# A mixer, MLP and routed-experts layer: a tile list in two parts with an early fetch, another order on VectorE at the batch border, and no negated output weights

## The chip, the cores and the metric

The kernel runs on one core of one Trainium2 chip. The metric is the device time of the whole kernel in microseconds (us), as the median of several runs; one execution more was taken with the profiler, and its trace is what all rows here come from. A core has five engines with a queue of instructions each: TensorE (PE, with its weight loads as PEld), VectorE (DVE), ScalarE (ACT), GpSimd (POOL) and SyncE (SP), and engines signal each other by semaphores. Each of them can put transfers on the DMA engines.

## What is computed

Sixteen sequences of 512 tokens with 256 channels go through one layer. In short, with `mod` giving six vectors per sequence:

```
h  = layernorm(x) * (1 + ca) + sa
xn = layernorm(h) * ln1_g + ln1_b
attn = windowed_attention(xn) @ W_O + b_O          (16 heads, window 64)
g  = sigmoid(xn @ W_ug[:, 128:] + b_g)
y  = scan(A, xn @ (B_w + W_u) + b_u) @ C_w         (state s = A*s + input)
x1 = h + g * attn + (1 - g) * y
x2 = x + ga * (x1 + gelu(layernorm(x1) @ W1 + b1) @ W2 + b2)
h2 = layernorm(x2) * (1 + cb) + sb
out = x2 + gb * (the two best of 8 experts for each token of h2, weighted by a softmax)
```

Each expert is a gated two-layer network with 512 hidden units. The third stage's work depends on the data: which tokens go to which expert is known only when the router has seen them.

## The kernel before, in words

Three stages follow each other, each a block of one program per engine; a block ends when all engines have ended it. Products are made to nearly float32 by splitting both operands into a high and a low float16 half and adding three products (`hi_lo_products`, lines 131 to 133).

**The mixer** (`mixer`, up to line 1160) takes a batch (one sequence) per turn; batch 0 and batch 15 are written out, the others are a loop. In a turn TensorE makes the projections (`project`), then runs over eight windows in a pipeline: scores by query, their maxima on VectorE (L1011), scores by key with the shift that VectorE copies out (`w_shift`, L1035), Exp on ScalarE, and the values. The step numbers s in the code are the pipeline's. At the end it makes four output tiles of 128 tokens (`outputs`, L757 to L775): `y`, the scan's output times C, in one half of a PSUM bank, and `att` in the other, which is the attention's output times W_O, plus b_O, **minus** `y`, by three more products with negated weights `w["nc"]`. So x1 = h + y + gate * att needs one fused operation for the gate and one for the sum on VectorE (`mix_tokens`, L980 and L983; the gate is half of one plus tanh), and one addition of `hres`, a copy of the modulated rows h, on GpSimd (L1146). Between the tiles TensorE transposes the next batch's rows, and after them it makes the next batch's keys (`project_keys`).

At the border of two batches the order on the queues matters. SyncE spreads the keys into their padded places (`spread_keys`, L543: four transfers for the high half, four for the low), stores x1 in between (L590), and copies h to `hres` (L559). VectorE makes the low keys (`low_keys`, L990), then at the head of its turn the moments of the following batch's input and the first three steps of an inverse root (`layer_norms` parts 0 and 1, L917 to L96); GpSimd finishes that root (L103 to L114), ScalarE normalises (L847), GpSimd modulates (`modulate`, L1121 and L1124), and VectorE at step 2 takes the moments of the result. The moments of x1 of the batch before are taken at step 1 (`x1_stats`) and their means at step 2.

**The MLP** (`mlp`) runs over the batches too. It also routes: three turns behind, `choose` and `place` on VectorE give each token its two places in a queue of rows per expert, and GpSimd sends the token's number and weight there (`send`, eight indirect transfers per batch, L1627). After the loop the last three batches are still to be placed; then `Plan.make` on VectorE builds the list of 71 tiles of 256 rows, each with its expert and its first row, from the final counts. The block ends when all sends have landed.

**The experts** (`experts`) run over the 71 tiles. SyncE loads a tile's queue entries (`load`), GpSimd gathers the rows (two transfers, L1985), SyncE transposes them (`turn`, two transfers, L1845), TensorE makes the up products of the tile and the down products of the one before, ScalarE and VectorE work between, and GpSimd adds the result to the output by two indirect transfers (`scatter`, L1995). Entries are loaded four tiles ahead, rows are gathered three ahead and turned two ahead, in six slots. Nothing of that starts before the block does.

## Time and profile before

| | us |
|---|---|
| median of 3 runs (1856.45 to 1861.79) | 1861.08 |
| the profiled execution | 1862.49 |
| its span, first to last instruction | 1860.7 |
| TensorE busy in it | 1670.6 (90%) |
| VectorE busy | 1369.1 (74%) |
| GpSimd busy | 1047.0 (56%) |
| ScalarE busy | 937.5 (50%) |

In a time line a row gives the start, the time taken, the engine, the line of the kernel, the operation, output and inputs, how many are merged, and in brackets how long the engine had been idle before and what released it. Matmuls are pipelined: the start of one to the start of the next is what it costs, not its own duration. An engine with a q behind its name (SPq) is the queue that issues transfers. In windows, PEclk is the granted clock as a share of the higher level, 2.4 GHz; 0.50 is the lower one, 1.2 GHz.

### The profile page before, as it was taken

What the parts mean: (1) busy time and instruction counts of PE and PEld (TensorE: products, weight loads), DVE (VectorE), ACT (ScalarE), POOL (GpSimd) and SP (SyncE); (2) the same over time, 40 slices, a digit from 0 to 9 for tenths busy, and PEclk for the clock granted to TensorE, in tenths of its full rate; (3) what the DMA queues carried; (4) which work ended last, traced back from release to release, by engine and by line L of the source; (5) the groups of instructions that cost most, each with busy time, mean ns of one, the idle gap of its engine ahead of it and who ended that gap; (6) DMA issues with size and microseconds to landing.
All of it is one profiled execution on the core that took longest, in us unless ns stands there. A gap on an engine that the chain in (4) does not pass through costs nothing. (4 is left out here: it accounts for less than half of the span.)

```text
span 1860.7 us, 64252 instructions
## 1 busy us (share of the span) xinstructions
PE 1670.6 (90%) x22568; PEld 1289.1 (69%) x22569; DVE 1369.1 (74%) x3166; ACT 937.5 (50%) x1756; POOL 1047.0 (56%) x1330
## 2 busy tenths in 40 slices
PE   4889999999999999889999999916999999999997
PEld 2666666666766666656666666615888888888886
DVE  7778878878777878658898888963666666666665
ACT  3345545545555555445565556603555555555553
POOL 5443333333333333335888888863666666666664
PEclk7899999999999999999999999967999999999998
DMA  5333333333333332335445545414876777766774
GB/s 161 93 96 96 97 96 97 96 96 96 96 96 96 96 96 79 90 109 176 151 149 161 143 131 152 137 40 103 133 131 129 131 134 131 135 127 127 133 127 70
DMA packets 248428, 215.57 MB, mean 116 GB/s; under 512 B 116149, under 2 KB 225144, under 8 KB 248113
## 3 DMA queue, kind: packets, MB, share of 16 engines
q1 hardware_dynamic: 194480, 138.35, 29.1%
q0 software_dynamic: 35904, 55.99, 16.3%
q10 hardware_dynamic: 17856, 18.37, 2.9%
q8 instruction: 161, 2.64, 0.6%
q14 instruction: 27, 0.21, 0.1%
HBM read 108.61 MB, written 62.12 MB: 92 GB/s over the span
## 5 line engine op out<-in xcount | busy, mean ns | idle before, releaser
L1995 POOL DMA_INDIRECT out<-experts_y,experts_entry x142 | 231.4, 1630 | 153.1 <-DVE experts_y L1971 118.2
L885 ACT ACTIVATE mixer_prob<-mixer_sc 128x1024 f32<-128x1024 f32 x128 | 131.0, 1024 | 186.1 <-PE mixer_sc L720 186.1
L1914 ACT ACTIVATE experts_g<-experts_pg,x_b 128x256 f32<-128x256 f32 x284 | 119.3, 471 | 204.3 <-PE experts_pv L133 204.2
L1936 DVE TENSOR_SCALAR experts_v<-experts_v 128x512 f32<-128x512 f32 x142 | 64.3, 453 | 189.0 <-ACT experts_v L1914 189.0
L131 PE MATMUL experts_pg<-experts_xT,x_w 128*128 128x256 f16 x568 | 155.7, 274 | 39.4 <-DMA experts_xT<-experts_rows 32.6
L1985 POOL DMA_INDIRECT experts_rows<-scratch_xs,experts_entry x142 | 153.0, 1078 | 66.3 <-issue 41.8
L1011 DVE TENSOR_REDUCE w_mx<-mixer_sc 128x8 bf16<-128x1024 f32 x128 | 156.1, 1219 | 40.1 <-PE mixer_sc L692 39.9
L1627 POOL DMA_INDIRECT scratch_queue<-mlp_entry,mlp_slot x128 | 154.7, 1209 | 42.1 <-issue 36.5
L1140 POOL TENSOR_TENSOR mixer_oTl<-mixer_on,mixer_oTh 128x128 f16<-128x128 f32 x128 | 54.3, 433 | 187.8 <-ACT mixer_oTh L895 187.4
L131 PE MATMUL experts_py<-x_w,experts_hh 128*128 x568 | 155.4, 274 | 2.0 <-DVE experts_hl L1948 2.0
L133 PE MATMUL experts_py<-x_w,experts_hl 128*128 x568 | 155.5, 274 | 0.0
L132 PE MATMUL experts_pg<-experts_xT,x_w 128*128 128x256 f16 x568 | 155.4, 274 | 0.0
L133 PE MATMUL experts_pg<-experts_xT,x_w 128*128 128x256 f16 x568 | 155.4, 274 | 0.0
L132 PE MATMUL experts_py<-x_w,experts_hh 128*128 x568 | 155.4, 274 | 0.0
L132 PE MATMUL experts_pv<-experts_xT,x_w 128*128 128x256 f16 x568 | 155.1, 273 | 0.0
L131 PE MATMUL experts_pv<-experts_xT,x_w 128*128 128x256 f16 x568 | 155.1, 273 | 0.0
L133 PE MATMUL experts_pv<-experts_xT,x_w 128*128 128x256 f16 x568 | 155.1, 273 | 0.0
L131 PE MATMUL mlp_po<-w_w_hi,mlp_hidh 128*128 128x256 f16 x512 | 139.6, 273 | 0.3 <-DVE mlp_hidl L1582 0.2
L133 PE MATMUL mlp_po<-w_w_hi,mlp_hidl 128*128 128x256 f16 x512 | 139.6, 273 | 0.0
L132 PE MATMUL mlp_po<-w_w_lo,mlp_hidh 128*128 128x256 f16 x512 | 139.5, 273 | 0.0
L720 PE MATMUL mixer_sc<-mixer_Qh,w_Kz 64*128 64x128 f16 x2048 | 135.1, 220 | 2.3 <-issue 2.3
L1914 ACT ACTIVATE experts_v<-experts_pv,x_b 128x256 f32<-128x256 f32 x284 | 119.4, 480 | 0.0
(368 smaller groups left out, 5368.8 us busy)
## 6 DMA issues: line engine op xcount, KB each, us to landing
w_V<-w_V SPq DMA_DIRECT2D x48, 256.0 KB, 4.5
w_Kz<-mixer_Kt SPq DMA_DIRECT2D x128, 64.0 KB, 2.4
mixer_hres<-mixer_h SPq DMA_DIRECT2D x16, 512.0 KB, 3.2
scratch_xs<-scratch_mod SPq DMA_DIRECT2D x64, 128.0 KB, 4.6
scratch_x<-w_x SPq DMA_DIRECT2D x16, 512.0 KB, 2.8
scratch_n<-w_x SPq DMA_DIRECT2D x32, 256.0 KB, 2.2
w_nrm<-scratch_n SPq DMA_DIRECT2D x16, 512.0 KB, 5.1
mlp_stage<-in_x_w SPq DMA_DIRECT2D x16, 512.0 KB, 4.1
```

Source lines behind the costliest of these rows:

```text
L131: pe.matmul(out, lhs[0], rhs[0], start=start, stop=False)
L132: pe.matmul(out, lhs[0], rhs[1], start=False, stop=False)
L133: return pe.matmul(out, lhs[1], rhs[0], start=False, stop=stop)
L720: last = pe.matmul(sc[:, 2 + h, at:at + P], Kz[half_rows(h), j, i, c, keys], queries(q, h, c, n), start=False, stop=(c + j == 2 and i == 1))
L885: act.activation(prob[:, n % 2, :].rearrange("p (c j) -> p c j", c=2), sc[:, 2:4, :], ACT.Exp, scale=SCALE).then_inc(exped.sem, 1)
L1011: dve.tensor_reduce(mx[:, s % 2, :].rearrange("p (h r) -> p h r", h=2)[:, :, 0:4], sc[:, 0:2, :].rearrange("p h (j k) -> p h j k", j=4), A ...
L1140: pool.tensor_tensor(oTl[:, :, tok], on[:, n % 4, :, :], oTh[:, :, tok], ALU.subtract).then_inc(oT_lo.sem, 1)
L1627: pool.indirect_dma_start(out=scratch["queue"], out_offset=bass.IndirectOffsetOnAxis(ap=slot[:, q, 2 * t + k:2 * t + k + 1], axis=0), in_= ...
L1914: act.activation(dst[:, q, f * ROWS:(f + 1) * ROWS], bank[:, q, f * ROWS:(f + 1) * ROWS], fn, bias=x["b1"][:, bass.ds(e, 1), bias + 2 * q ...
L1936: dve.tensor_scalar(v[:, q, :], v[:, q, :], -8.0, 10.0, ALU.max, ALU.min).then_inc(v_cut.sem, 1)
L1985: pool.indirect_dma_start(out=rows[:, s, t, :], out_offset=None, in_=scratch["xs"], in_offset=bass.IndirectOffsetOnAxis(ap=entry[:, s, t, ...
L1995: pool.indirect_dma_start(out=out, out_offset=bass.IndirectOffsetOnAxis(ap=entry[:, s, t, 0:1].bitcast(I32), axis=0), in_=y[:, s % 2, t, : ...
```

## The change

Three parts go together. The output tile `att` no longer subtracts `y` on TensorE; `w["nc"]` and its preparation are gone. GpSimd turns the tanh into the gate itself (two operations per batch); VectorE makes gate * att into a new tile `share` and (gate - 1) * y into `mix`; GpSimd adds `share` to `hres` and subtracts `mix`, eight operations per batch for four. On VectorE the statistics of the batch after next are taken at the end of a turn, ahead of the low keys, and those of x1 a step earlier. And the tile list is made in two parts: from the counts of the first 13 batches the first six tiles, which hold only full tiles, and the rest in the experts' block; the first four tiles' entries, three tiles' rows and two tiles' transposes are fetched in the MLP's block, in buffers that now outlive it (the MLP's own tiles lie in them while they are not needed), while the sends of the last two batches move into the experts' block, ahead of all else on GpSimd.

```diff
@@ mixer, TensorE: outputs
-                hi_lo_products(pe, att, [sth[:, tok], stl[:, tok]], [a[:, 0, :] for a in w["nc"]], False, False)
                 pe.matmul(att, w["ones"][:], w["bo3"][:], start=False, stop=True).then_inc(out_mm.sem, 1)
...
@@ mixer, VectorE: mix_tokens and body
                 if t == 0:
-                    dve.wait_ge(gate_sb.sem, gate_sb.at(b, 2))
+                    dve.wait_ge(opened.sem, opened.at(b, 2))
+                    dve.wait_ge(x1_sb.sem, x1_sb.at(b, 0))
                 dve.wait_ge(out_mm.sem, out_mm.at(b, t + 1))
-                dve.scalar_tensor_tensor(out=mix[:, t, :], in0=mix[:, t, :], scalar=1.0, in1=out_bank[t][:, 0:D],
-                                         op0=ALU.add, op1=ALU.mult).then_inc(gated.sem, 1)
+                dve.tensor_tensor(share[:, t, :], out_bank[t][:, 0:D], mix[:, t, :], ALU.mult).then_inc(gated.sem, 1)
                 dve.wait_ge(gated.sem, gated.at(b, t + 1))
-                dve.scalar_tensor_tensor(out=mix[:, t, :], in0=mix[:, t, :], scalar=0.5,
-                                         in1=out_bank[t][:, D:], op0=ALU.mult, op1=ALU.add
-                                         ).then_inc(mixed.sem, 1)
+                dve.scalar_tensor_tensor(out=mix[:, t, :], in0=mix[:, t, :], scalar=-1.0, in1=out_bank[t][:, D:],
+                                         op0=ALU.add, op1=ALU.mult).then_inc(mixed.sem, 1)
...
-                if not last:
-                    layer_norms(dve, b + 1, 0)
-                    layer_norms(dve, b + 1, 1)
+                if first:
+                    layer_norms(dve, 1, 0)
+                    layer_norms(dve, 1, 1)
...
-                    start.negate(dve)
+                if not first:
+                    x1_stats(dve, b - 1)
                 for s in steps:
...
                         if s == 1:
-                            x1_stats(dve, b - 1)
-                        if s == 2:
                             x1_mean(dve, b - 1)
...
                 mix_tokens(b, 3)
+                if not last and not (isinstance(b, int) and b == NB - 2):
+                    layer_norms(dve, b + 2, 0)
+                    layer_norms(dve, b + 2, 1)
                 if not last:
                     low_keys(b + 1)
@@ mixer, GpSimd: body
                 pool.tensor_tensor(stl[:], st[:], sth[:], ALU.subtract).then_inc(st_lo.sem, 1)
+                for u in range(2):
+                    wait_alone(pool, gate_sb.sem, gate_sb.at(b, u + 1), pool_passed)
+                    pool.tensor_scalar(mix[:, 2 * u:2 * u + 2, :], mix[:, 2 * u:2 * u + 2, :], 0.5, 0.5, ALU.mult,
+                                       ALU.add).then_inc(opened.sem, 1)
                 inverse_deviation(NB if last else b + 1, 1)
...
                 for t in range(TT):
+                    pool.wait_ge(gated.sem, gated.at(b, t + 1))
+                    pool.tensor_tensor(x1[:, t, :], share[:, t, :], hres[:, t, :], ALU.add).then_inc(x1_sb.sem, 1)
+                    pool.wait_ge(x1_sb.sem, x1_sb.at(b, 2 * t + 1))
                     pool.wait_ge(mixed.sem, mixed.at(b, t + 1))
-                    pool.tensor_tensor(x1[:, t, :], mix[:, t, :], hres[:, t, :], ALU.add).then_inc(x1_sb.sem, 1)
+                    pool.tensor_tensor(x1[:, t, :], x1[:, t, :], mix[:, t, :], ALU.subtract).then_inc(x1_sb.sem, 1)
@@ mlp, SyncE after its loop
+            sp.wait_ge(tiles.planned.sem, PLANNED_EARLY)
+            sp.wait_ge(sent.sem, 16 * 2 * TT * (NB - 3))
+            for s in range(LEAD + 1):
+                ahead.load(sp, s, s)
+            for s in range(2):
+                wait_alone(sp, ahead.row_in[s].sem, 16 * RT, sp_passed)
+                ahead.turn(sp, s)
@@ mlp, VectorE after its loop
             place(NB - 3, 1)
+            tiles.make_early(dve)
...
             place(NB - 1, 3)
-            tiles.make(dve)
@@ mlp, GpSimd after its loop
-            for q, a in enumerate((NB - 3, NB - 2, NB - 1)):
-                send(a, q + 1)
-            pool.wait_ge(sent.sem, 16 * 2 * TT * NB)
+            placed(NB - 3)
+            ahead.send(pool, 1, (0, 1), ahead.sent_late)
+            wait_alone(pool, row_out.sem, row_out.at(NB - 3, 0), pool_passed)
+            for s in range(LEAD):
+                wait_alone(pool, ahead.entry_in[s].sem, 16, pool_passed)
+                ahead.gather(pool, s, (NB - 3) * L)
+            ahead.send(pool, 1, (2, 3), ahead.sent_late)
@@ Plan
+    def make_early(self, dve):
+
+        dve.wait_ge(self.made.sem, 5)
+        self.count(dve, self.early[:], 0, self.full[:])
+        self.step(dve, dve.tensor_tensor_scan(self.cum[:], self.ones[:], self.full[:], 0.0, ALU.mult, ALU.add))
+        self.find(dve, 0, EARLY, self.full, 0.0)
...
@@ experts: every engine after its first six tiles; SyncE; VectorE; GpSimd
+            eng.wait_ge(tiles.planned.sem, PLANNED)
...
             def load(tile, i, s):
-                r = row_of(sp, tile)
+                if isinstance(tile, int) and tile == EARLY:
+                    sp.wait_ge(tiles.planned.sem, PLANNED)
+                    sp.wait_ge(ahead.sent_late.sem, 16 * 2 * TT * 3)
                 sp.wait_ge(added[s].sem, added[s].at(i, 0))
...
-            for s in range(LEAD + 1):
-                load(s, 0, s)
-            turn(0, 0, 0)
-            turn(1, 0, 1)
             loop(sp, body)
...
+            tiles.make(dve)
...
             loop(dve, body)
...
-            for s in range(LEAD):
-                gather(s, 0, s)
+            for q in (2, 3):
+                ahead.send(pool, q, range(TT), ahead.sent_late)
             loop(pool, body)
```

The early list is 15 small steps behind the placing (`count` 4, the scan, `find` 10; one copy of the counts is taken in the last turn of the loop), the other list 21. `ahead` is an object of the new class `Lead`: its `load`, `turn`, `gather` and `send` issue the same transfers as the functions of these names before, in its own buffers.

## Rows read from the trace of the kernel before

**Rows 1.** Stages by window: mixer, the hole, experts (busy us, granted clock, DMA)

```profile
0.00:801.56 801.56, 711.32 (x14192) 519.78 (x14194) 624.85 (x1381) 386.50 (x644) 318.91 (x722) 0.97 0.36 97
...
1213.31:1273.20 59.89, 5.46 (x105) 4.69 (x105) 27.14 (x115) 4.47 (x7) 35.50 (x37) 0.55 0.27 64
1273.20:1860.74 587.54, 567.94 (x5112) 497.59 (x5112) 366.15 (x639) 303.98 (x711) 376.82 (x276) 0.99 0.68 124
```

**Rows 2.** Time line, TensorE, an output tile's negated products and what follows

```profile
457.01 0.27 PE L131 MATMUL mixer_pm<-w_nc_hi,mixer_sth 128*128 128x256 f16 x1
...
457.34 0.27 PE L775 MATMUL mixer_pm<-w_bo,w_ones 128*128 128x256 bf16 x1
```

**Rows 3.** Time line and source lines, the mixer's tail on VectorE, GpSimd

```profile
459.57 0.96 DVE L1017 RECIPROCAL mixer_rden<-mixer_pj 128x128 f32<-128x128 f32 x1 [1.05 <-PE mixer_pj L744]
461.27 0.48 POOL L1140 TENSOR_TENSOR mixer_oTl<-mixer_on,mixer_oTh 128x128 f16<-128x128 f32 x1 [2.99 <-ACT mixer_oTh L895]
488.14 0.20 POOL L103 TENSOR_TENSOR mixer_nt<-mixer_rs 128x8 f32<-128x8 f32 x1 [3.77 <-DVE mixer_rs L96]
...
L1146 POOL TENSOR_TENSOR w_x<-mixer_mix,mixer_hres x64: 721/726/1174, 86.6 to 799.3; 128x256 f32<-128x256 f32 x64
L1638 POOL TENSOR_TENSOR mlp_xb<-mlp_xb,mlp_ga x64: 717/732/1643, 823.4 to 1215.4; 128x256 f32<-128x256 f32 x64
```

**Rows 4.** Time line, SyncE's queue, VectorE at a batch border

```profile
470.71 0.42 SPq L590 DMA_DIRECT2D scratch_x<-w_x  x1
...
475.16 0.54 SPq L559 DMA_DIRECT2D mixer_hres<-mixer_h  x1
...
467.72 1.39 DVE L917 BATCH_NORM_STATS2 mixer_stats<-mixer_x 128x6 f32<-128x256 f32 x4
```

**Rows 5.** Time line, end of the mixer: GpSimd's last low half, TensorE's next product

```profile
795.69 0.43 POOL L1140 TENSOR_TENSOR mixer_oTl<-mixer_on,mixer_oTh 128x128 f16<-128x128 f32 x1 [3.01 <-ACT mixer_oTh L895]
...
801.56 0.52 PE L1313 MATMUL mlp_pj<-w_identf,w_nrm 128*128 128x128 f32 x3 [3.27 <-PEq L412]
```

**Rows 6.** Waits in the mixer (total, times, longest), and windows around one

```profile
PE mixer_sc L708 <- DVE w_shift L1035: 39.0, 42, 3.3
POOL mixer_h L1121 <- DMA mixer_hres<-mixer_h: 30.7, 11, 3.1
...
482.95:484.87 1.92, 0.00 (x0) 0.00 (x1) 1.58 (x6) 0.00 (x0) 1.41 (x2) 1.00 0.00 0
484.87:488.40 3.53, 3.53 (x78) 3.18 (x82) 3.05 (x10) 1.21 (x2) 0.20 (x1) 0.53 0.31 69
```

**Rows 7.** Time line, VectorE in the hole: after a placing, and two planning steps

```profile
1219.49 1.40 DVE L1474 BATCH_NORM_STATS2 mlp_stats<-mlp_x 128x6 f32<-128x256 f32 x4
...
1242.05 0.17 DVE L1696 TENSOR_TENSOR plan_cnt<-w_base,plan_start 128x8 f32<-128x8 f32 x1
...
1243.12 0.24 DVE L1702 TENSOR_SCALAR plan_tile<-plan_tile,plan_cum 1x71 f32<-1x71 f32 x1
```

**Rows 8.** Time line, GpSimd in the hole: first and last of 24 sends

```profile
1220.27 1.00 POOL L1627 DMA_INDIRECT scratch_queue<-mlp_entry,mlp_slot  x1 [2.12 <-DVE mlp_ids L1555]
...
1253.13 0.96 POOL L1627 DMA_INDIRECT scratch_queue<-mlp_entry,mlp_slot  x1 [0.30 <-issue]
```

**Rows 9.** Time line, experts' start; DMA of 1286 to 1294 (40 slices, tenths)

```profile
1257.98 3.85 SPq L1837 DMA_DIRECT2D experts_entry<-scratch_queue  x4
...
1260.66 1.00 POOL L1985 DMA_INDIRECT experts_rows<-scratch_xs,experts_entry  x1 [6.57 <-DMA experts_entry<-scratch_queue]
1273.20 0.39 PE L131 MATMUL experts_pg<-experts_xT,x_w 128*128 128x256 f16 x1 [32.63 <-DMA experts_xT<-experts_rows]
1280.88 0.43 DVE L1936 TENSOR_SCALAR experts_v<-experts_v 128x512 f32<-128x512 f32 x1 [32.90 <-ACT experts_v L1914]
1296.84 0.27 PE L131 MATMUL experts_pg<-experts_xT,x_w 128*128 128x256 f16 x1
...
DMA  0000000006994676478999895777210000000000
```

More of the change, by code:

```diff
@@ L1163, with mlp @@
 POOLED = (0, 1, 2, 3)
-def mlp(nc, din, w, x_w, scratch, out, NB, keep, capacity):
+def mlp(nc, din, w, x_w, scratch, out, NB, keep, capacity, ahead):
     assert NB <= 2 * E
@@ L1190, in mlp @@
         rows = m.sb("rows", [P, TT, 2, D], F16)
-        entry = m.sb("entry", [P, SENDS, TT, 2, 2])
+        entry, slot, tiles = ahead.sends, ahead.slot, ahead.tiles
         gap = m.sb("gap", [P, TT])
@@ L1574, in body @@
                     place(b - 3)
+                if last:
+                    tiles.note(dve)
                 if behind >= 1:
@@ L1647, in body @@
                 if behind >= 3:
-                    send(b - 3)
+                    placed(b - 3)
+                    ahead.send(pool, 0, range(TT), sent)
                 residual(b)
@@ new lines, in constants, with step, note, find @@
+        pool.memset(self.used[:], 0.0).then_inc(self.made.sem, 1)
+    def step(self, dve, ins):
+        ins.then_inc(self.planned.sem, 1)
+        self.steps += 1
+        dve.wait_ge(self.planned.sem, self.steps)
+    def note(self, dve):
+        self.step(dve, dve.tensor_copy(self.early[:], self.keep["base"][:]))
+    def find(self, dve, lo, hi, per, fill):
+        n = hi - lo
+        tile, ex, before, first = (ap[:, lo:hi] for ap in (self.tile, self.ex, self.before, self.first))
+        ge, gn = self.ge[:, lo:hi, :], self.gn[:, lo:hi, :]
+        per_expert = lambda ap: ap[0:1, :].unsqueeze(1).to_broadcast([1, n, E])
+        step = lambda ins: self.step(dve, ins)
+        step(dve.tensor_tensor(ge, tile.unsqueeze(2).to_broadcast([1, n, E]), per_expert(self.cum), ALU.is_ge))
+        step(dve.tensor_reduce(ex, ge, AX.X, ALU.add))
+        step(dve.tensor_tensor(gn, ge, per_expert(per), ALU.mult))
+        step(dve.tensor_reduce(before, gn, AX.X, ALU.add))
+        step(dve.tensor_tensor(first, tile, before, ALU.subtract))
+        step(dve.tensor_scalar(first, first, fill, float(ROWS), ALU.add, ALU.mult))
+        step(dve.scalar_tensor_tensor(out=first, in0=ex, scalar=float(self.capacity), in1=first, op0=ALU.mult,
+                                      op1=ALU.add))
+        step(dve.tensor_scalar(ex, ex, float(E - 1), None, ALU.min))
+        step(dve.tensor_copy(self.keep["tiles"][:, 0, lo:hi], ex))
+        step(dve.tensor_copy(self.keep["tiles"][:, 1, lo:hi], first))
@@ new lines, in count @@
+    def count(self, dve, rows, more, out):
+        shift = ROWS.bit_length() - 1
+        self.step(dve, dve.tensor_tensor(self.cnt[:], rows, self.start[:], ALU.subtract))
+        self.step(dve, dve.tensor_scalar(self.cnti[:], self.cnt[:], float(more), None, ALU.add))
+        self.step(dve, dve.tensor_scalar(self.cnti[:], self.cnti[:], shift, None, ALU.logical_shift_right))
+        self.step(dve, dve.tensor_copy(out, self.cnti[:]))
+    def make_early(self, dve):
[3 more added lines that the diff above has]
+        self.find(dve, 0, EARLY, self.full, 0.0)
@@ new lines, in make @@
+    def make(self, dve):
+        used = self.used[:, 0:E]
+        step = lambda ins: self.step(dve, ins)
+        step(dve.tensor_tensor(self.left[:], self.cum[:], self.full[:], ALU.subtract))
+        step(dve.tensor_scalar(self.left[:], self.left[:], -1.0, float(EARLY), ALU.mult, ALU.add))
+        step(dve.scalar_tensor_tensor(out=used, in0=self.left[:], scalar=0.0, in1=self.full[:], op0=ALU.max, op1=ALU.min))
+        self.count(dve, self.keep["base"][:], ROWS - 1, self.whole[:])
+        step(dve.tensor_tensor(self.left[:], self.whole[:], used, ALU.subtract))
+        step(dve.tensor_tensor(self.skip[:], self.whole[:], self.used[:, 1:E + 1], ALU.subtract))
+        step(dve.tensor_tensor_scan(self.cum[:], self.ones[:], self.left[:], 0.0, ALU.mult, ALU.add))
+        late = self.tile[:, EARLY:]
+        step(dve.tensor_scalar(late, late, self.cum[0:1, E - 1:E], None, ALU.min))
+        self.find(dve, EARLY, self.n_tiles, self.skip, self.used[0:1, 0:1])
@@ L1778, in experts @@
         m = Memory(nc, ctx, "experts_")
[L1779 to L1782 removed]
+        entry, rows, xT, tiles = ahead.entry, ahead.rows, ahead.xT, ahead.tiles
+        entry_in, row_in, turned = ahead.entry_in, ahead.row_in, ahead.turned
         g = m.sb("g", [P, 2, 2 * ROWS])
@@ L1983, in gather @@
                 wait_alone(pool, entry_in[s].sem, entry_in[s].at(i + 1, 0), passed)
-                for t in range(RT):
-                    pool.indirect_dma_start(
-                        out=rows[:, s, t, :], out_offset=None, in_=scratch["xs"],
-                        in_offset=bass.IndirectOffsetOnAxis(ap=entry[:, s, t, 0:1].bitcast(I32), axis=0)
-                    ).then_inc(row_in[s].sem, 16)
+                ahead.gather(pool, s)
             def scatter(tile, i, s):
```

156 lines of the change are left out of this document (76 added, 80 removed).

## The prediction

> **What bounds the kernel now.** I read the stages by window first, then who waits for whom, and last the time lines of the two places that the change touches. The windows show TensorE nearly full everywhere and one hole [rows 1]: in the mixer TensorE is busy 711 of 802 us, in the experts 568 of 588 us, and in the 59.9 us between the MLP's last product and the experts' first one it works 5.5 us. So a product removed from a full stage is time saved, and the hole is mostly time that could be saved.
>
> **Part 1: the negated products.** Each of the four output tiles of a batch loses three products with the negated weights. They run back to back: from the first of the three to the one behind them is 0.33 us, 0.109 us each [rows 2]. Twelve per batch are 1.31 us. Not all of it stays. The last output tile needs the last window's low half, which is made by the chain VectorE, ScalarE, GpSimd: from the reciprocal's start at 459.57 to the end of GpSimd's piece at 461.75 are 2.18 us [rows 3], and about 0.1 us more for the two signals at its ends. Between the values product that starts this chain and the last tile TensorE has two output tiles: 26 products of 0.109 us (2.83 us) before, 20 (2.18 us) after, beginning some 0.07 us ahead of the reciprocal. So the cover is gone and TensorE waits about 0.2 us. Bounds: 0 and 0.5 us, the spread of such short waits. I keep 1.1 us per batch.
>
> In exchange, GpSimd gets work. The two scalings of the gates (128x512) come after the low half of the states, where GpSimd next waits 3.77 us for VectorE's second seeds [rows 3]; a 128x512 operation at twice the 128x256 price is 1.45 us, two are 2.9 us, inside that wait. The sum of the outputs is now two operations per tile where there was one: eight at the median of 0.73 us with about 0.04 us between them [rows 3], 6.2 us from 461.4 (the last low half, 0.3 us sooner), so they end at 467.6. Behind them SyncE's queue has the store of that sum, issued at 470.71, then the low keys' spread, then the copy of the modulated rows at 475.16 [rows 4]. With everything 1.1 us earlier the store could go at 469.6: two us of room, no cost. VectorE keeps its count: a product and a fused operation for two fused operations, four times.
>
> In the last batch no next batch covers this. GpSimd starts the eight operations after the piece that begins at 795.69 [rows 5], 0.3 us earlier than before, and ends at 801.9; before, the last addition began at 799.3 and ended at 800.0 [rows 3]. The MLP's first product, at 801.56 [rows 5], follows 1.9 us later. Mixer: 15 times 1.1 is 16.5, less 1.9: **14.6 us**.
>
> A rule bears on GpSimd's price. The row shows a median of 0.73 us and a longest of 1.17 us for the same addition, and 1.64 us for another one of that size [rows 3]. The Trainium skill ("SBUF — State Buffer", Who interferes with whom) says that a VectorE instruction with two SBUF inputs takes the port pair from a GpSimd one that reads SBUF, for its whole length. By it, only the addition that meets VectorE's split of the transposed rows is slow, since the new product and fused operation take one input from PSUM; the sum stays as it is.
>
> **Part 2: VectorE's order at the border.** The first half of the next statistics (four moments, 1.39 us, and their seeds, some 2.6 us in all [rows 4]) moves from the head of a batch to the tail of the one before, ahead of the low keys; the moments of the summed rows move from step 1 to ahead of step 0, the means from step 2 to step 1. The low keys wait in the new order and end about 1 us later. What waits for them is SyncE, whose queue has the store of 470.71 ahead of them [rows 4], and the first scores, behind all projections on TensorE; both are covered. The input of two batches ahead is loaded well before the tail, so the earlier wait for it is free. What could be gained: TensorE waits 39.0 us in 42 pieces for the shift that VectorE writes [rows 6], and the longest piece of nearly each batch, 1.92 us in the one shown [rows 6], is at step 2, where VectorE waits for GpSimd's modulated rows. In 11 of 14 batches GpSimd in turn waits for the copy that SyncE issues at 475.16 [rows 4, 6], and that does not move. I take **0**; the ends are 0 and the whole, 14 times 1.9, 27 us. After that wait the granted clock is sometimes at the lower level for 3.5 us (0.53 in that stretch [rows 6]), some 1.7 us each.
>
> **Part 3: the tile list in two parts.** VectorE's tail runs without a pause and now has 15 more small steps before the last two batches are placed. They stand behind the placing that ends at 1219.5 [rows 7], so the early list is there at 1222.7. Five such steps took from 1242.05 to 1243.12, 0.214 us each [rows 7]: 3.2 us, and the last placing ends at 1245.3 instead of 1242.05. Before, 16 steps of planning and GpSimd's last sends, to 1254.1, came behind it [rows 7, 8]; now the block can end there. GpSimd has 8 sends and 6 gathers in that time, at the pitch of the sends, 0.96 and 0.30 us between, 1.26 us [rows 8]. Four sends from 1220.27 end at 1225.3; the first entry is issued at some 1223.7 and its gather can start 2.7 us later (1257.98 to 1260.66 before [rows 9]), at 1226.4; ten more end at 1239, covered. From that gather's start to the first product were 12.5 us before [rows 9]: the first tile is turned at 1239, the second at some 1241.5, covered by 4 us.
>
> After the end of a block the first product came 1.2 us later at 801.56; the experts read a tile's number first, for which I add 0.7 us, an estimate. First product at **1247.2 instead of 1273.20** [rows 9]. The main list's 21 steps now open the experts on VectorE: the 16 took 5.93 us (1242.05 [rows 7] to 32.90 us ahead of 1280.88 [rows 9]), five more make 7.0 us, to 1253.5. VectorE was first needed 7.68 us after the first product [rows 9], at 1254.9: covered.
>
> The late sends are not. GpSimd's first work in the experts is 16 sends, 20.2 us from 1246.5, so the gather of the fourth tile starts at 1266.9. A gather with its transposes takes 5.1 us (the traffic of the gather and the transposes issued at 1286.6 to 1288.3 had ended by 1292.0 [rows 9]) plus 0.2 and at most 5.4 for the transposes: 10.7 us; in the crowded start before, 12.5 us. The fourth tile is turned at 1277.6 to 1279.4. TensorE would reach it 23.64 us after its start (1273.20 to 1296.84 [rows 9]), at 1270.8. It waits 6.8 us, then runs at the lower clock for a while, 1.7 us as after the shorter wait [rows 6]. I take the steady 10.7, as few gathers are in flight: the fourth tile comes 1296.84 less 1277.6, 19.2 us, less 1.7: **17.5 us** earlier. Later tiles have slack: the sixth's entry waits for the late sends only, and each tile gives GpSimd 8 us for 6 us of issues. Ends: 12 us (12.5 us gather, two clock stretches, a slow start of 2 us) and 26 us (no wait).
>
> **Sum.** 14.6 + 0 + 17.5 = 32.1 us. The profiled execution took 1862.5 us (span 1860.7), so 1830.4; the median of the runs is 1.4 us below that execution, and the forecast is **1829.0 us**.
>
> **Rivals.**
> (a) The fourth tile is not late, because the sends or the fetch go faster than priced: 8.5 us more, 1820.5 us. For it: the room of the late sends is a sum of sixteen prices; against it: the pitch of the sends is very steady [rows 8]. Chance 0.13.
> (b) The border of two batches gives: the step-2 wait goes, 27 us, with some five clock stretches of 1.7 us: 1829 less 35, 1794 us. For it: three batches of 14 waited for the normalised rows, not for the copy; against it: the other eleven [rows 6]. Chance 0.07.
> (c) The mixer keeps nothing, because the last output tile and its chain set its pace: 16.5 us less gain, 1845.5 us. Against it: TensorE has no pause there before the change. Chance 0.11.
> (d) Slower: GpSimd's eight operations are held off by VectorE at the tail of each batch. At 1.64 us each [rows 3], 13.4 us, they end at 474.8, SyncE's queue is 5.2 us late and with it the spread keys and the copied rows: 14 times 5.2 is 73 us, 1902 us. It decides from 2.3 us per batch (32.1 over 14), when they end at 471.9, that is at 1.3 us per operation. Against it: a median of 0.73 us over 64 [rows 3]. Chance 0.05.
>
> **Numbers.** The forecast itself has 0.64. The range reaches from 1812 (case a, with the 1.31 us kept whole and some luck in the clock) to 1846 (case c); it leaves out b, d and the far ends, about 0.17. About 0.3%, 5.6 us, is what a measurement can tell from no change. Faster takes in the forecast, a, b and c; slower is d's greater part; the rest is the same.
>
> **What would show it.** Right: no negated products; about 46 us per batch with the 1.9 us wait of step 2 still there; a first expert product some 26 us sooner after the MLP's last one, and one pause of 5 to 9 us at the fourth tile. Wrong: a new wait of the first scores for the spread keys (d), no step-2 wait (b), pauses ahead of the last output tile (c), or no pause at the fourth tile (a).

## The result, and the profile after

The changed kernel took 1849.5 us (median of 20 runs, 1843.1 to 1855.81) beside 1856.89 us for the kernel before (20 runs, 1850.76 to 1863.9): a ratio of 0.9965, 95% interval 0.9951 to 0.9978, some 6.5 us faster. The forecast was 1829.0 us with a range of 1812 to 1846. The profiled execution after took 1848.96 us (span 1847.2), at its own median; that of before lay 5.6 us above the new median of before, so the two traces differ by 13.5 us of span.

The stages by window, after (columns as in [rows 1]; the stretches are the mixer, the MLP, the hole, the first three tiles with the wait of the fourth, and the experts from the fourth tile on):

```profile
0.00:801.15 801.15, 687.04 (x14001) 496.43 (x14002) 627.34 (x1379) 388.06 (x644) 381.28 (x818) 0.97 0.36 97
801.15:1213.53 412.38, 386.54 (x3160) 267.35 (x3160) 350.11 (x1033) 242.51 (x394) 314.25 (x299) 0.99 0.50 148
1213.53:1247.59 34.06, 5.47 (x106) 4.70 (x105) 25.48 (x120) 4.47 (x7) 19.66 (x20) 0.58 0.44 109
1247.59:1279.89 32.30, 23.86 (x192) 19.90 (x193) 19.08 (x40) 14.02 (x31) 22.72 (x22) 0.87 0.42 60
1279.89:1847.20 567.31, 548.20 (x4920) 478.42 (x4920) 351.92 (x615) 289.52 (x680) 372.12 (x272) 0.99 0.68 125
```

TensorE is busy 24 us less in the mixer (687 for 711 [rows 1]), and the mixer is 0.4 us shorter. The hole shrank from 59.9 to 34.1 us. From the MLP's last product to the fourth tile it is 66.4 us instead of 83.5 (1213.31 to 1296.84 [rows 9]): 17.2 us gained. From there to the end it is 567.3 us instead of 563.9, and the MLP took 0.6 us more: 0.4 + 17.2 - 0.6 - 3.4 = 13.6. So the third part came nearly as forecast, and most of the miss is the mixer: 14.2 us of the 18.6 between the forecast sum of 32.1 and the 13.5 of the traces. Where TensorE waits there, after (total us, times, longest):

```profile
PE mixer_sc L707 <- DVE w_shift L1031: 49.0, 40, 3.3
PE mixer_pj L134 <- issue: 7.1, 13, 0.9
PE mixer_sc L707 <- DMA w_Kz<-mixer_Kt: 6.2, 4, 2.1
PE mixer_sc L719 <- issue: 5.8, 8, 1.4
PE mixer_pv L737 <- DMA w_V<-w_V: 5.6, 11, 1.0
```

The wait for the shift has grown from 39.0 to 49.0 us [rows 6], and one for V's moves is new. The time line of one border of two batches, after:

```profile
471.15 0.45 SPq L589 DMA_DIRECT2D scratch_x<-w_x  x1
...
474.74 0.54 SPq L558 DMA_DIRECT2D mixer_hres<-mixer_h  x1
...
480.11 2.36 POOL L1124 TENSOR_TENSOR mixer_h<-w_nrm,mixer_shsc 128x1024 f32<-128x1024 f32 x1 [5.25 <-DMA mixer_hres<-mixer_h]
...
484.94 1.41 DVE L915 BATCH_NORM_STATS2 mixer_stats<-mixer_h 128x6 f32<-128x256 f32 x4 [3.02 <-POOL mixer_h L1127]
...
486.53 0.39 PE L707 MATMUL mixer_sc<-w_twoI,w_maskq 64*128 64x512 bf16 x2 [2.74 <-DVE w_shift L1031]
```

The chain of step 2 is read from top to bottom: the copy to hres, GpSimd's h (written over the rows that the copy reads, so GpSimd waits for it to land), VectorE's moments, the shift, TensorE. I count from the first product of the keys in that turn (463.71 before, 464.45 after). The copy is issued at +10.3 us; before it was +11.45 [rows 4]. So SyncE issues it sooner, as the prediction had it. But GpSimd starts h at +15.7 where it started at +14.7, in this row of the time line before:

```profile
478.45 2.36 POOL L1121 TENSOR_TENSOR mixer_h<-w_nrm,mixer_shsc 128x1024 f32<-128x1024 f32 x1 [2.91 <-DMA mixer_hres<-mixer_h]
```

The copy takes 5.4 us from issue to use instead of 3.3. It is so all through the mixer: GpSimd's idle time before h went from 30.7 us in 11 batches [rows 6] to 76.1 in 14,

```profile
POOL mixer_h L1124 <- DMA mixer_hres<-mixer_h: 76.1, 14, 6.3
```

and the copy's median time from issue to landing (last column of the DMA issues of the mixer) was, before,

```profile
mixer_hres<-mixer_h SPq DMA_DIRECT2D x15, 512.0 KB, 3.2
```

and is, after,

```profile
mixer_hres<-mixer_h SPq DMA_DIRECT2D x15, 512.0 KB, 5.5
```

What lies beside it is seen in the DMA of a short window, 475.5 to 477.5, after (queue: packets, MB, share of 16 engines):

```profile
q1 hardware_dynamic: 176, 0.57, 77.8%
q8 instruction: 1, 0.02, 5.1%
```

One packet of the instruction queue: 16384 bytes, 1.63 us long, just as the copy's packets begin. It is a load of code, on one of the 16 DMA engines. There are nine of them in each turn of the mixer's loop, before and after. In the kernel before the one near the copy starts at +9.6 us and has ended long before the copy; after, it starts at +11.3.

That it is one engine shows in the copy's landing: it raises its semaphore 16 times, and in each of the 14 turns after, 15 of the 16 come 2.8 to 3.2 us behind the issue; the sixteenth comes at 5.3 to 6.2 in 13 turns and at 3.7 in the other. Before, ten of 14 turns have all 16 by 3.24 us, and in the latest, which has them by 4.04, they come together, from 3.63 on (worked out from the records of the semaphore).

### The profile page after: what moved, and what is told of

It reads as the page before. It is cut to its first block and busy times, and to the rows that moved or that the text cites. A ratio compares the mean times of both kernels' runs of the same rounds, so it can differ in the third digit from the quotient of the medians.

```text
span 1847.2 us, 64091 instructions
## 1 busy us (share of the span) xinstructions
PE 1651.1 (89%) x22376; PEld 1266.8 (69%) x22377; DVE 1373.9 (74%) x3185; ACT 938.6 (51%) x1756; POOL 1110.0 (60%) x1428
## 5 line engine op out<-in xcount | busy, mean ns | idle before, releaser
L2070 POOL DMA_INDIRECT out<-experts_y,lead_entry x142 | 232.5, 1638 | 151.7 <-DVE experts_y L2048 118.1
L1802 POOL DMA_INDIRECT lead_rows<-scratch_xs,lead_entry x142 | 153.5, 1081 | 50.3 <-issue 42.7
L1811 POOL DMA_INDIRECT scratch_queue<-lead_sends,lead_slot x128 | 153.4, 1198 | 43.5 <-issue 33.0
L134 PE MATMUL experts_pg<-lead_xT,x_w 128*128 128x256 f16 x568 | 156.4, 275 | 18.3 <-issue 8.9
L136 PE MATMUL experts_pg<-lead_xT,x_w 128*128 128x256 f16 x568 | 156.0, 275 | 0.0
L135 PE MATMUL experts_pg<-lead_xT,x_w 128*128 128x256 f16 x568 | 156.0, 275 | 0.0
L134 PE MATMUL experts_pv<-lead_xT,x_w 128*128 128x256 f16 x568 | 155.7, 274 | 0.0
L135 PE MATMUL experts_pv<-lead_xT,x_w 128*128 128x256 f16 x568 | 155.7, 274 | 0.0
L136 PE MATMUL experts_pv<-lead_xT,x_w 128*128 128x256 f16 x568 | 155.6, 274 | 0.0
L134 PE MATMUL mlp_po<-w_w_hi,lead_rows 128*128 128x256 f16 x512 | 139.6, 273 | 0.3 <-DVE lead_rows L1599 0.2
L136 PE MATMUL mlp_po<-w_w_hi,lead_rows 128*128 128x256 f16 x512 | 139.6, 273 | 0.0
L135 PE MATMUL mlp_po<-w_w_lo,lead_rows 128*128 128x256 f16 x512 | 139.5, 273 | 0.0
```

What stands on the lines that cost most here:

```text
L134: pe.matmul(out, lhs[0], rhs[0], start=start, stop=False)
L135: pe.matmul(out, lhs[0], rhs[1], start=False, stop=False)
L136: return pe.matmul(out, lhs[1], rhs[0], start=False, stop=stop)
L1802: pool.indirect_dma_start(out=self.rows[:, s, t, :], out_offset=None, in_=self.scratch["xs"][0:n_rows, :] if n_rows else self.scratch["xs" ...
L1811: pool.indirect_dma_start(out=self.scratch["queue"], out_offset=bass.IndirectOffsetOnAxis(ap=self.slot[:, q, 2 * t + k:2 * t + k + 1], axi ...
L2070: pool.indirect_dma_start(out=out, out_offset=bass.IndirectOffsetOnAxis(ap=entry[:, s, t, 0:1].bitcast(I32), axis=0), in_=y[:, s % 2, t, : ...
```

## The experiments

Theory A is that this load holds up the copy: one of the 16 engines serves its eight packets of the copy only when the load is through, and the copy has landed when its last engine has. The sixteen signals above already speak for it. Theory B is that the copy is late because x1's store and the moves of V lie closer to it now; C, that the load is another engine's than TensorE's and has nothing to do with the products left out.

One remark on the texts below: the figures they give for GpSimd's start of h (+18.3, +17.0, +16.63) are those of the second of its two operations on h, 2.4 us behind the first; their differences hold. The sixteenth signal, in the first of them at about +15.1, comes at +15.8 in the median of the turns.

The runs were made on three chips. The kernel before takes 1858.44 us on the first (the runs with 26, 64, 100 and 206 waits) and 1866.46 and 1866.16 us on the two others. The expected times start from the first, so for the other runs the ratio to the kernel before is what can be compared; I give its 95% interval in brackets.

**Moving the code, nothing else (three runs).** TensorE is idle from 15 to 25 us, so instructions put there cost little there (26 of them moved the second batch's keys by 0.1 us, 206 by 2.8), and push all later code of this engine on. Two calls make one instruction; 52, 128 and 200 of them make the 26, 64 and 100 of the texts.

```diff
             start.modulation(pe)
+            for _ in range(52):
+                pe.wait_ge(start.c_made.sem, 3)
             pe.wait_ge(start.made.sem, 1)
             transpose_x(0)
```

> The changed kernel with 26 more waits on TensorE, on a semaphore long since raised, in its idle time of 15 to 25 us ahead of the first transposes: the same work, but all of TensorE's later code stands 26 instructions further on. Theory A (a code load): in the changed kernel a 16 KB packet of the instruction queue starts 11.3 us after the first product of the keys, on one of the 16 DMA engines, just ahead of the copy of h to hres; 15 of the copy's 16 semaphore writes come 12.8 to 13.05 us after that product and the last one only at about 15.1, so that GpSimd starts h at +18.3 us (batch medians; kernel before +17.0) and TensorE waits 2.75 us instead of 1.95 in step 2. If the load is TensorE's, it goes to about +9.8 here (kernel before +9.6), the copy lands at about +13, GpSimd starts h at +16 to +16.5, the step-2 wait falls to 1 us or less, and the kernel takes 1849.5 less 14 x (0.8 to 1.5), that is 1828 to 1838 us. Theory B (the copy is late because x1's store and the moves of V now lie closer to it): landing, wait and time stay, 1847 to 1852 us. Theory C (the load is another engine's): it stays at +11.3, and so does the time.

1825.99 us, ratio to the kernel before 0.9827 (0.981 to 0.9843), that is 32.1 us of the 1858.44 it takes beside it. The load sits at +9.3 to +9.8 in most turns, and the lines of this run that answer to those above are

```profile
PE mixer_sc L707 <- DVE w_shift L1033: 38.0, 37, 3.3
```

```profile
POOL mixer_h L1126 <- DMA mixer_hres<-mixer_h: 59.1, 14, 4.8
```

```profile
mixer_hres<-mixer_h SPq DMA_DIRECT2D x15, 512.0 KB, 3.2
```

The copy lands in 3.2 us again, and some 24 us come back for the same work. B and C fall: store, moves and work are the same, and the load moves with TensorE's code. From the keys to the end of the step-2 wait it is 21.05 us in the mean of 14 turns where the changed kernel has 22.25, 17 us in all. The rest is not worked out; the granted clock is part of it (a median of 0.966 over the changed kernel's runs, 0.970 over the four faster ones here). The trace is the slowest of the five executions (1835.81 us), and its mixer is only 15.7 us shorter; with 64 waits it is 23.1 us shorter. Of the expectation two figures were off: the step-2 wait is 1.9 us, as in the kernel before, not 1 us or less, and the time is 2 us below the expected 1828 to 1838.

> The same with 64 waits. Theory A: the load goes to about +8 us, beside x1's store and ahead of the low keys; the copy of h lands at about +13 and the time is 1828 to 1838 us, unless the low keys' own transfers become late by it (a wait for them in step 1 of up to 1.5 us in some batches, then 1838 to 1848). Theory B and C: 1847 to 1852 us.

1826.09 us (0.9825, 0.9808 to 0.9841), the load at +7.4 to +7.9 in most turns, no more waits for the low keys than before; again 2 us below the expected range.

> The same with 100 waits. Theory A: the load goes to about +5 us, beside the high keys, with nothing of the copy of h near it, and the next load, now at +18.9, goes to about +15, into the end of the moves of V; the time is 1826 to 1838 us. Theory B and C: 1847 to 1852 us.

1827.0 us (0.9834, 0.9818 to 0.9851), though the load is at +7.3 to +8.3 and not at +5. Any place off the copy will do.

**The same in the kernel before (two runs).**

> The kernel before with 206 more waits on TensorE in the same idle time, which is 50 instructions short of a whole 256 and so moves the load that starts at +9.6 us to about +12.4, where the copy of h lies in this kernel (its packets run from +12.65 to +14.1). Theory A: the copy lands about 1 to 1.7 us later, the step-2 wait grows from 1.95 to 3 to 3.6 us, and the kernel takes 1857 + 14 x (1 to 1.7), that is 1871 to 1881 us (the waits themselves may cost up to 2 us at the start). Theory B and C: 1855 to 1860 us.

1862.58 us, ratio 1.0026 (1.0014 to 1.0037), 4 us slower. The aim was missed: the load went to +14.2 to +15.7, behind the copy. That is a look at the kernel with no load near the copy at all, and GpSimd then never waits for it, but for ScalarE's normalised rows:

```profile
POOL mixer_h L1123 <- ACT w_nrm L849: 33.0, 14, 2.4
```

So in the kernel before the copy's landing was worth 0.5 us a turn at most, since the normalised rows let it start at +14.2 anyway. Why it is 4 us slower stays open: the start is part of it (the second batch's keys begin 2.8 us later), but in its trace the mixer as a whole is 4.8 us shorter than before.

> The kernel before with 222 waits in TensorE's idle time at the start: the 206 of the earlier run brought the load that starts at +9.6 us to +14.7, behind the copy of h (aim missed by 2 us); 16 more should bring it to about +12.3 to +13, amid the copy's packets (+12.65 to +14.1). Theory A: one of the copy's 16 engines is then held up by 1 to 1.5 us, the copy lands that much later than the +14.1 of the kernel before, the step-2 wait grows from 1.95 to about 3 us, and the time is 4 us (the run with 206) plus 14 x 1 to 1.5 above the kernel before: 18 to 25 us slower. Rival: what made the changed kernel's copy late is peculiar to that kernel, and this one is 3 to 6 us slower, as with 206 waits.

1891.27 us beside 1866.16 on this chip, ratio 1.0127 (1.0097 to 1.0156), 24 us slower than the kernel before where 206 instructions made 4: sixteen more that do nothing. The load starts at +10.9 to +12.1 in most turns, and

```profile
POOL mixer_h L1123 <- DMA mixer_hres<-mixer_h: 61.2, 15, 5.2
```

```profile
mixer_hres<-mixer_h SPq DMA_DIRECT2D x15, 512.0 KB, 5.5
```

That is the changed kernel's 5.5 us, made in the old kernel by the place of its code alone, and again by one of 16 signals. The stretch from the keys to the end of the step-2 wait is 1.3 us longer than before (22.34 for 21.03), 18 us in 14 turns; another 4 us are the later start. Turn by turn the packets tell the same (us from the copy's issue; worked out from the records of single packets):

```
kernel        copy issued at   load from, to      copy's first packet   GpSimd starts h
before            475.16       -1.85, -0.57            +1.19                +3.29
after             474.74       +0.95, +2.57            +1.19                +5.38
after              95.61       +1.41, +2.41            +1.19                +6.17
after             333.86       +0.38, +1.43            +1.19                +3.81
after, 26         465.87       -1.82, -0.55            +1.19                +3.32
before, 222       493.75       +0.95, +2.66            +1.20                +5.45
before, 222       738.18       +3.29, +4.30            +1.20                +4.39
```

In 13 of the 14 turns after, the load starts between +0.9 and +1.4 and GpSimd between +5.4 and +6.3; in the one turn where it starts at +0.38 the copy is nearly on time. An estimate of the size: 128 packets of 4096 bytes are eight per engine, each of 0.16 us alone and some 0.3 us beside V's moves, as the records of 474.74 have them; behind a load that ends at +2.57 eight such packets end at +3.9 to +5.0. The copy landed at +5.30.

The Trainium skill ("Runtime: NRT & Kernel Launch", Instruction fetch mechanics) has code refilled in blocks of 16 KiB, 256 instructions, by a DMA queue of the sequencer's own, with a cost that is mostly hidden. The size agrees with the 16384 bytes here, and the block with the 206 instructions, which moved the load later, as 50 fewer would, and not earlier. Mostly hidden it is for TensorE, but not wholly. In the mixer (60 to 760 us) of all 14 traces, every pause of TensorE over 0.15 us that ends on nothing the profile shows ("issue") ends 1.2 to 1.7 us behind the end of a load: 26 pauses, 12.3 us in all, before, and 27, 17.6 us, after, beside 131 loads in each; of random moments 11% would lie so. That TensorE waits for its code there is inferred from this timing; no run tested it. For the transfer beside the load the runs show 2 us a turn.

**The parts one by one (three runs).** Without the first and second part:

> The kernel before with the third part alone (two-part tile list, early fetch); in the mixer nothing is changed, TensorE's code there included. By the prediction's term the border gives 17.5 us (ends 12 and 26), so 1858 less 17.5: 1840 us (1832 to 1846). A rival: the part's own cost in the MLP block (its shared buffers, the longer list) eats half of it, 1848 to 1852 us.

1850.1 us beside 1866.46, ratio 0.9907 (0.9875 to 0.994): 17.4 us, interval 11 to 23; the term was 17.5. (The time itself is above the expected 1832 to 1846 because this chip's kernel before is 8 us slower.)

The first part alone is the kernel before with the hunks of `outputs`, `mix_tokens` and GpSimd's gates and additions, and 25 instructions in the idle time:

> The kernel before with the first part alone (no products with negated output weights, the gates opened and the sum completed on GpSimd), with 25 waits that hold TensorE's code in the loop where it is in the kernel before (the 24 instructions of the 12 products left out ahead of the loop, and a wait). By the prediction's term 14.6 us (1.1 us per batch in 15 batches, less 1.9 in the last): 1843 us where the kernel before takes 1858. Theory A: this term holds when the load stays at +9.6 us. A rival, that part 1 gains nothing or little since GpSimd's added work holds up the chain to the step-2 wait: 1853 to 1860 us.

1853.47 us beside 1866.16, ratio 0.9936 (0.9917 to 0.9956): 12 us, interval 8 to 15; the term was 14.6. The time lies in the rival's 1853 to 1860 only because of the slower chip; a gain of next to nothing is outside the interval. In its trace the MLP's first product comes 13.9 us ahead of [rows 5]:

```profile
787.63 1.09 PE L1318 MATMUL mlp_pj<-w_identf,w_nrm 128*128 128x128 f32 x4 [6.13 <-PEq L409]
```

Without the second part, and with the 26 waits (the waits and the form of the loop are not shown):

```diff
-                if first:
-                    layer_norms(dve, 1, 0)
-                    layer_norms(dve, 1, 1)
+                if not last:
+                    layer_norms(dve, b + 1, 0)
+                    layer_norms(dve, b + 1, 1)
...
-                if not first:
-                    x1_stats(dve, b - 1)
                 for s in steps:
...
                         if s == 1:
+                            x1_stats(dve, b - 1)
+                        if s == 2:
                             x1_mean(dve, b - 1)
...
-                if not last and not (isinstance(b, int) and b == NB - 2):
-                    layer_norms(dve, b + 2, 0)
-                    layer_norms(dve, b + 2, 1)
```

> The changed kernel without its second part (VectorE's order at the border of two batches as before), with the 26 waits that put TensorE's code where it lay before. Theory A with a second part worth nothing, as predicted: the same as the changed kernel with 26 waits, 1826 us (1823 to 1829). A rival: the earlier normalization of x and the earlier statistics of x1 are worth something once the code load is out of the way (in the kernel before with 206 waits GpSimd never starts h ahead of +16.63 us, whenever the copy lands), then 1830 to 1840 us.

1826.04 us (0.9799, 0.9752 to 0.9845): without the second part the kernel is as fast as with it, as far as these runs tell: the ratio with it was 0.9827 (0.981 to 0.9843) on the first chip, and the two intervals overlap. So part 2 by itself gains nothing that can be measured here, as forecast: it would let GpSimd start h at +12.8 instead of +14.2, and in the run with 26 waits the copy lands at +14.1 to +15.2.

**The copy earlier on its queue (three runs).** If the copy's landing sets step 2, issuing it earlier must help, and the second part with it (no run has the earlier copy without the second part).

```diff
+                sp.wait_ge(x1_sb.sem, x1_sb.at(b, 0))
+                sp.wait_ge(s_h.sem, s_h.at(b, 2))
+                sp.dma_start(hres[:], h[:]).then_inc(h_kept.sem, 16)
                 sp.wait_ge(k_lo.sem, k_lo.at(b, 2))
                 spread_keys(1, k_low_spread)
...
-                sp.wait_ge(x1_sb.sem, x1_sb.at(b, 0))
-                sp.wait_ge(s_h.sem, s_h.at(b, 2))
-                sp.dma_start(hres[:], h[:]).then_inc(h_kept.sem, 16)
```

> The changed kernel with the copy of h to hres issued on SyncE's queue ahead of the four spreads of the low keys, right behind x1's store (it waits only for GpSimd's last addition of the batch before and for h, both done by +5.3 us); no waits added on TensorE, so the code load stays at +11.3 us. Theory A and the reading that the landing of this copy sets the step-2 wait: the copy is issued at about +7.4 instead of +10.3 and lands at about +11, ahead of the load; GpSimd starts h when the normalized x is there, +12.7 to +13.5 instead of +18.3; the step-2 wait (2.75 us) is gone, the low keys land 0.7 us later or more, with the load among them, and cost up to 1.5 us in step 1. 1849.5 less 14 x (1.2 to 2.7): 1811 to 1833 us. A rival: another chain takes the place of the wait at once (VectorE's order in step 2), and no more than 14 x 0.5 us come back: 1842 to 1849 us.

1819.4 us beside 1866.46 (0.9736, 0.9701 to 0.9772). The copy is issued at +7.0 to +8.4, GpSimd starts h at +12.8 with the normalised rows, and the step-2 wait is gone; what is left is 0.66 us one step later (a text below calls it step 2), as in the turn that begins at 176.45:

```profile
189.25 2.74 POOL L1124 TENSOR_TENSOR mixer_h<-w_nrm,mixer_shsc 128x1024 f32<-128x1024 f32 x1 [2.36 <-ACT w_nrm L845]
...
196.41 0.39 PE L707 MATMUL mixer_sc<-w_twoI,w_maskq 64*128 64x512 bf16 x2
...
200.08 0.39 PE L707 MATMUL mixer_sc<-w_twoI,w_maskq 64*128 64x512 bf16 x2 [0.66 <-DVE w_shift L1031]
```

> The same order on SyncE's queue, with 64 waits on TensorE as in the run of 1826.1 us, so that the load is at about +7.5. Theory A and the landing as the bound: the step-2 wait of that run (1.8 us) goes, 1826 less 14 x (1.2 to 1.8): 1801 to 1810 us; the load now stands near the copy's start (+7.5 to +9), which by theory A could hold the copy up by 1 us without harm, as the normalized x comes only at +12.7. The rival as above: 1820 to 1826 us.

1817.95 us (0.9751, 0.9714 to 0.9789), 8 us better than the runs without the earlier copy (by the ratio to the kernel before, 14 us better than the one with 64 waits), but no faster than the run before, and above the 1801 to 1810 expected; by the ratio it would be 1812 on the first chip. Here the load lies on the copy again: it lands 5.3 us behind its issue in the median, at about +12.9, and this holds GpSimd up by 0.6 us at most, as the normalised rows come no sooner than +12.8. What keeps the time up shows in TensorE's waits:

```profile
PE mixer_sc L707 <- DVE w_shift L1033: 17.9, 32, 3.4
PE mixer_sc L707 <- DMA w_Kz<-mixer_Kt: 17.6, 15, 3.9
```

Half of the wait for the shift is gone (37.8 us in the first run with 64 waits), and the low keys, now behind the copy on the same queue, are late in every turn. So x1's store goes behind them:

```diff
                 spread_keys(1, k_low_spread)
+                if not (isinstance(b, int) and b == 0):
+                    store_x1(b - 1)
...
-                sp.wait_ge(x1_sb.sem, x1_sb.at(b, 2 * TT))
-                sp.dma_start(scratch["x1"][bass.ds(b, 1), :, :].rearrange("a (t p) d -> p (a t) d", p=P),
-                             x1[:]).then_inc(x1_out.sem, 16)
```

> As the run with the copy of h first and 64 waits on TensorE (1818 us), with x1's store moved on SyncE's queue behind the four low spreads of the next batch, so that nothing but the high keys and the copy stands ahead of these. In that run TensorE waits 1.06 us per batch in step 1 for the low keys (15 waits, 17.6 us), which land at +13.7 us behind x1's store, the copy and themselves, and 0.66 us in step 2. Reading: the chain of this one queue sets both waits; the low keys are issued about 1 us earlier and find the DMA engines free of x1's 512 KB (2.9 us from issue to landing), so the step-1 wait goes and the time is 1818 less 14 x (0.7 to 1.1): 1802 to 1809 us. A rival: x1's store now holds up the moves of V behind it, which step 2 wants at about +18 (values of the first windows), or the normalization of x1 behind the store; then 1815 to 1822 us.

1813.25 us beside 1866.16 (0.9724, 0.9691 to 0.9756), 4 us outside what was expected and 5 us below the run before, within the spread of the two (the intervals overlap).

```profile
PE mixer_sc L712 <- DVE w_shift L1038: 20.6, 41, 2.1
PE mixer_sc L696 <- issue: 9.2, 12, 1.3
...
PE mixer_sc L712 <- DMA w_Kz<-mixer_Kt: 4.5, 6, 2.2
```

The low keys' wait fell from 17.6 to 4.5 us, but the shift's is 2.7 us longer and gaps in which nothing shown is waited for 4.5 us longer (4.7 in the run before); by their timing these, too, stand behind code loads.

**The fourth tile (one run).**

```diff
-            for s in range(LEAD):
+            for s in range(LEAD + 1):
                 wait_alone(pool, ahead.entry_in[s].sem, 16, pool_passed)
                 ahead.gather(pool, s, (NB - 3) * L)
...
-                if left(tile, LEAD):
+                if left(tile, LEAD) and not (isinstance(tile, int) and tile == 0):
                     gather(tile + LEAD, *slot_after(i, s, LEAD))
```

> The same, and the fourth tile of the experts is gathered on GpSimd's queue with the first three, ahead of the 20 late sends, instead of behind them. The prediction's reading of the fourth tile's wait (8.2 us in the run of 1818 us: its gather stands behind 16 sends of 1.26 us): the wait goes, and with it some 2 us at the half clock behind it, less 2.5 us by which the late sends end later (they are wanted by the entry of the seventh tile, some 50 us later): 8 to 10 us less than the run with x1's store later. A rival: the tile is late for another reason (its turn of xT on SyncE's queue, or the fifth tile's gather is late next), 0 to 3 us less.

1806.18 us (0.9676, 0.9638 to 0.9714), 7 us less than the run before it, where the intervals of the two just overlap; the wait itself is 7.2 us shorter. TensorE's wait for a tile's rows at the start of the experts, without and with the earlier gather:

```profile
PE experts_pg L134 <- DMA lead_xT<-lead_rows: 8.3, 1, 8.3
```

```profile
PE experts_pg L134 <- DMA lead_xT<-lead_rows: 1.1, 1, 1.1
```

What is left is the fifth tile's, 33.3 us after the first product: its gather now stands behind the sixteen sends. This version is the fastest of the study, 3.2% below the kernel before.

## Why the prediction was wrong

**Part 3 was right.** First expert product at 1247.59 (forecast 1247.2). The fourth tile waited 7.8 us (6.8) and started at 1279.89 (1277.6); its gather is issued at 1267.67 (1266.9; the prediction's own 1246.5 and 20.2 make 1266.7), behind the sixteen sends. The time line, after:

```profile
1247.59 0.39 PE L134 MATMUL experts_pg<-lead_xT,x_w 128*128 128x256 f16 x1 [3.19 <-issue]
...
1266.41 0.96 POOL L1811 DMA_INDIRECT scratch_queue<-lead_sends,lead_slot  x1 [0.30 <-issue]
1267.67 1.25 POOL L1802 DMA_INDIRECT lead_rows<-scratch_xs,lead_entry  x1 [0.30 <-issue]
```

Of the 3.4 us that the rest took longer some 2 us are the clock behind that wait, for which 1.7 were reckoned (a mean of 0.98 granted over the first 100 us, 1.00 before); the others stay open. With them the term is 13.8 us in these traces, and 17.4 in the runs of the part alone.

**Part 1, the price, was right.** The products are gone, and ahead of the last output tile TensorE pauses 0.16 us in each batch, where 0.2 us were reckoned:

```profile
463.08 0.27 PE L773 MATMUL mixer_sc<-w_bo,w_ones 128*128 128x256 bf16 x1
463.35 0.28 PE L134 MATMUL mixer_pv<-w_c_hi,mixer_sth 128*128 128x256 f16 x1
```

GpSimd's eight operations run at a median of 0.73 us each (15 of the 128 at 1.17 us, as many as before), and the two on the gates at 0.63 us (1.45 reckoned). The wait at the mixer's end grew with the eight, by 2.85 us where 1.9 were reckoned (3.27 us [rows 5] to 6.12):

```profile
801.15 1.09 PE L1328 MATMUL mlp_pj<-w_identf,w_nrm 128*128 128x128 f32 x4 [6.12 <-PEq L409]
```

Alone, with TensorE's code held in place, the part gives 12 us (8 to 15) for a term of 14.6.

**What failed is the step "I keep 1.1 us per batch".** It took for granted that a chain whose issues come 1.1 us sooner ends 1.1 us sooner, with "two us of room, no cost" on SyncE's queue. The queue had the room. But the prediction counted the 12 products as time only. They are instructions too, 24 with their weight loads, and they were left out of the batch that is written out ahead of the loop as well. So the loop's code moved against the borders of the loads, and a load went from +9.6 to +11.3, into the copy that step 2 waits for. The prediction had that copy issued earlier and took its 3.3 us from issue to use as fixed; it measured 5.4. In the mean of 13 turns the stretch from the keys to the end of that wait became 1.3 us longer (+21.0 to +22.3), and what follows 0.9 us shorter. The rival in which the mixer keeps nothing had nearly the size, 1845.5 us, but for another reason, a long pause ahead of the last output tile, which is not there. With the load off the copy and nothing else changed, the kernel is 32.1 us faster than the one before (29 to 35), and the forecast's sum was 32.1 us; that they agree to the tenth is luck, since the parts alone gave 17.4 and 12. The forecast's level had a smaller fault of its own: it started from a median of three runs, 1861.08 us, where twenty give 1856.89.

**Part 2 was right**, at 0 within what the runs can tell, and for the reason given: the copy lands last. Only with the copy issued earlier does GpSimd start h with the normalised rows, at +12.8; in the traces without the second part it never starts ahead of +14.2.

## What to carry to other kernels

When instructions are taken out of, or put ahead of, a long loop, look in the trace for the packets of the instruction queue and see which transfers now lie beside them; a wait that has grown though everything on its chain is issued sooner is a sign of it. The copy over 16 engines was as late as its latest engine, so one 16 KB load was enough; the sixteen signals of the transfer tell it from a copy that is late as a whole, whose signals here came together. And a transfer that a chain waits for is best issued as early as its inputs allow: here that gained by itself, and it also took away the dependence on where the code happens to lie (1819.4 us with the load at about +11.3, 1817.95 with it at about +7.5, on the copy). It made what stands behind it on the same queue later, so that is to be looked at next.

## What was not expected of the hardware

Loads of TensorE's code share the DMA engines with the kernel's transfers: nine per turn of the mixer, 16384 bytes and 0.9 to 1.8 us each. One beside a 512 KB copy moved its landing from 3.2 to 5.5 us after its issue, and sixteen instructions without any work, in an idle stretch 15 us into the kernel, made 1862.6 us into 1891.3 us (on two chips, 1.0026 and 1.0127 times the kernel before). The delay is one engine's: 15 of the copy's 16 signals came on time. And TensorE's own unexplained pauses in the mixer, 10 to 20 us per run, all end 1.2 to 1.7 us behind the end of such a load.
